# An image-and-text transformer block on one core: maxima by pairs of heads, the maximum inside the key block, a convolution by strips, and routing in three parts

## The chip, the cores and the metric

One core of a Trainium2 chip. The time is that of the device in microseconds (us), the median of the runs. TensorE multiplies (its weights are loaded by instructions of their own, PEld in the tables), VectorE (DVE) and ScalarE (ACT) work element by element, GpSimd (POOL) does some of that and issues DMAs, SyncE (SP) issues the other DMAs.

## What is computed

16 images (256 x 256, three colours) and 16 texts (128 rows of 256). Each image becomes 256 rows by a grey value and two 3x3 edge filters; with the text these are N = 384 tokens of C = 256. Then attention with 16 heads of 16, in a causal window of 64 with a linear bias, and a mixture of 8 experts with the best 2 taken, and a shared expert:

```python
gray = jnp.einsum('bchw,c->bhw', x, w)[:, None]
edge = abs(conv(gray, scharr)).sum(axis=1) / 2          # 2 filters, zero padding
h = jnp.concatenate([edge, txt], axis=1)
h = h + attn(layernorm(h))      # softmax(q k / 4 + slope * (m - n), windowed) v, projected
h = h + ffn(layernorm(h))       # softmax routing, top 2 of 8 experts, plus a shared expert
```

## The kernel before, in words

Attention runs image by image: `images` calls each engine's `body` for images 0 and 1, then a loop with two images in each pass, then the last two. A product in full precision is three f16 matmuls of high and low parts (`mm3`, `*_h` and `*_l`). After all images come the experts by tiles of 256 tokens (56 tiles) and a last pass over the images; they begin at 880 us and the change leaves them alone.

An image has four quads of four heads, one head in each of PSUM banks 0 to 3. `smax` (L516) computes the scores with queries as rows, four row groups of TensorE side by side, and adds `mask_a`; `row_max` (L1156) reduces each row on VectorE, `max_turn` (L532) transposes the maxima, `augment` (L1164) turns them into `aug_r`, and `scores` (L547) computes the scores again with keys as rows, in four steps, the last of which adds bias and minus the maximum through `aug_l` and `aug_r`. `softmax_exp` (L869) exponentiates the four banks on ScalarE, `attend` (L570) multiplies by the values into banks 4 and 5. Other work shares banks 6 and 7 and stands between the quads: the projection of the image before, q and k of the next image (`qk`), its convolution (`conv`, L475), the two normalisations, the gate and its routing (`route`, L1197), the places of the tokens (`places`). The order of each engine is written out by hand in its `body`.

The convolution multiplies two tiles of 128 image rows by band matrices, and the rows across the tiles' edges come as `seam`, which eight small DMAs (`load_seam`, L354) copy after GpSimd has made the low part of the grey values (`gray_low`, L1491). GpSimd also takes in the weights of one expert in each of the first eight images: `weights_split` (L1516) casts them to f16 and subtracts, `weights_in` (L1504) issues the next load, and `gray_low` stands behind both in `body` (L1538):

```python
                ao_low(i, 0)
                if back1:
                    shared_bias(i - 1)
                if e is not None:
                    weights_split(e, e + 1)
                    if more:
                        weights_in(e + 1, e + 2)
                if after_next(i):
                    gray_low(i + 2)
```

## Time and profile before

| | us |
|---|---|
| median of 3 runs (1405.48 to 1411.70) | 1410.33 |
| profiled execution, its own time | 1406.28 |
| its span, first to last instruction | 1404.6 |
| setup, until the first image | 66.3 |
| image 0 | 42.6 |
| images 1 to 7 (with weights) | 356.6 |
| images 8 to 14 | 319.9 |
| image 15 and the last attention product | 46.6 |
| routing of the last images, tables | 48.0 |
| experts and last pass | 524.6 |

The page gives each engine's busy share of the span: TensorE 83%, VectorE 65%, ScalarE 44%, GpSimd 34%. A row of busy times by stretch has the stretch and its length, then the busy time (and number of instructions) of PE, PEld, DVE, ACT and POOL, the granted TensorE clock as a share of full speed, the DMA engines' share and GB/s. A row of the timeline has start, length, engine, line, operation, output <- input, partitions x elements, how many were merged, and in brackets the idle time ahead of it and what ended it; SPq is SyncE's queue. A row of groups has line, engine, operation and form, the count, busy us and mean ns, and idle time ahead.

### The profile page before, as it was taken

To read this page: it belongs to the slowest core of one execution; us is meant where nothing else is said; L and a number is where in the kernel's file an instruction comes from. 1 tells how busy PE (TensorE), PEld (TensorE's weight loads), DVE (VectorE), ACT (ScalarE), POOL (GpSimd) and SP (SyncE) were. 2 spreads that over 40 slices of the span, in tenths; PEclk is the share of its full clock that TensorE was granted. 3 is DMA by queue.
4 is the path that set the end of the run, shared out by engine and by line. 5 is a ranking of instruction groups with operands and counts; after the bars stand their busy time and mean duration, and the time that the engine had idled before them with its cause. 6 is when DMAs were issued, how large, how long until landed. Compare 5 with 4: busy or idle time off the path is not lost.

```text
span 1404.6 us, 43271 instructions
## 1 busy us (share of the span) xinstructions
PE 1172.1 (83%) x15146; PEld 908.5 (65%) x15147; DVE 912.8 (65%) x2335; ACT 619.3 (44%) x1441; POOL 472.1 (34%) x609
## 2 busy tenths in 40 slices
PE   1588787787787888898889860899999999999997
PEld 1356565565565665665666540799999999966665
DVE  5355676676676777776777655466666666657776
ACT  1233442442343344334433320566666666644443
POOL 0333453563573433312332133011111111146665
PEclk8699999999999999999999985899999999999998
DMA  3211212212221121111111013332323232426665
GB/s 128 81 33 59 82 47 78 86 47 81 82 74 54 55 70 47 51 65 60 47 62 40 24 54 119 100 88 78 90 75 90 75 90 75 127 85 215 209 207 168
DMA packets 70612, 119.29 MB, mean 85 GB/s; under 512 B 9362, under 2 KB 49874, under 8 KB 70482
## 3 DMA queue, kind: packets, MB, share of 16 engines
q1 hardware_dynamic: 53618, 67.75, 14.3%
q0 software_dynamic: 16864, 49.60, 11.5%
q8 instruction: 107, 1.75, 0.5%
q14 instruction: 23, 0.19, 0.0%
HBM read 68.88 MB, written 48.23 MB: 83 GB/s over the span
## 4 chain that ended last, share of the span: by engine, by line
PE 53%; issue 14%; DVE 13%; POOL 10%; ACT 4%; SPq 2%; DMA 2%; ACTq 0%; DVEq 0%; POOLq 0%
PE ps L256 13%; PE ps L258 12%; PE ps L257 12%; PE ps L580 5%; POOL w_l L1533 3%; PE ps L528 3%; POOL xs_scratch L1501 2%; ACT prob L874 2%; PE ps L741 2%; DVE mx L1161 1%; POOL w_h L1529 1%; PE ps L559 1%; SPq L364 1%; PE ps L496 1%; PE ps L536 1%
## 5 line engine op out<-in xcount | busy, mean ns | idle before, releaser
L1467 POOL TENSOR_TENSOR one_p<-zero 128x1 f32<-128x1 f32 x114 | 24.0, 211 | 491.8 <-DVE yo L1388 306.6
L256 PE MATMUL ps<-xe_h,w_h 128*128 128x256 f16 (+1 forms) x672 | 184.0, 274 | 1.3 <-issue 0.9
L258 PE MATMUL ps<-xe_h,w_l 128*128 128x256 f16 (+1 forms) x672 | 183.7, 273 | 0.0
L257 PE MATMUL ps<-xe_l,w_h 128*128 128x256 f16 (+1 forms) x672 | 183.7, 273 | 0.0
L1376 DVE TENSOR_TENSOR hT_l<-hs,hT_h 128x256 f16<-128x256 f32 (+3 forms) x216 | 98.0, 454 | 122.2 <-ACT hs L972 118.8
L1161 DVE TENSOR_REDUCE mx<-ps 128x4 f32<-128x768 f32 (+1 forms) x192 | 154.9, 863 | 25.6 <-PE ps L528 24.9
L963 ACT ACTIVATE u<-ps,bias 128x256 f32<-128x256 f32 (+3 forms) x216 | 106.9, 495 | 142.5 <-PE ps L258 141.6
L874 ACT ACTIVATE prob<-ps 128x512 f32<-128x512 f32 x256 | 132.0, 603 | 80.8 <-PE ps L559 80.8
L256 PE MATMUL ps<-w_h,hT_h 128*128 (+3 forms) x480 | 132.1, 275 | 9.2 <-DVE hT_l L1376 9.1
L1369 DVE SCALAR_TENSOR_TENSOR prd<-ps,bias,u 128x256 f32<-128x256 f32 (+3 forms) x216 | 110.2, 510 | 40.8 <-ACT u L963 27.1
L258 PE MATMUL ps<-w_h,hT_l 128*128 (+3 forms) x480 | 131.4, 274 | 0.0
L257 PE MATMUL ps<-w_l,hT_h 128*128 (+3 forms) x480 | 131.3, 273 | 0.0
L971 ACT ACTIVATE hT_h<-prd 128x256 f16<-128x256 f32 (+3 forms) x216 | 94.1, 436 | 36.6 <-DVE prd L1369 36.6
L1599 POOL DMA_INDIRECT yg<-ys_scratch,idxc x96 | 99.6, 1038 | 31.5 <-issue 31.4
L1489 POOL TENSOR_TENSOR aoT_l<-aof,aoT_h 128x384 f16<-128x384 f32 x32 | 29.3, 914 | 224.9 <-ACT aoT_h L887 224.9
L544 PE MATMUL ps<-mask_t,ident_h 128*128 128x192 f16 (+1 forms) x768 | 88.5, 238 | 18.9 <-DVE aug_r L1168 18.8
L1501 POOL DMA_INDIRECT xs_scratch<-xn,idx x96 | 94.0, 980 | 26.8 <-issue 24.4
L483 PE MATMUL ps<-gray_h,band_h 128*128 128x256 f16 x192 | 58.9, 307 | 51.3 <-DMA seam<-gray_l 49.2
L580 PE MATMUL ps<-prob,v_pad 128*32 128x192 f32 (+1 forms) x1536 | 96.2, 319 | 2.1 <-ACT prob L874 2.1
L580 PE MATMUL ps<-prob,ones_v 128*32 128x192 f32 (+1 forms) x1536 | 94.7, 313 | 2.2 <-issue 2.2
L972 ACT ACTIVATE hs<-prd 128x256 f32<-128x256 f32 (+3 forms) x216 | 91.8, 425 | 0.0
L544 PEld LDWEIGHTS ps<-mask_t,ident_h 128*128 128x128 f16 x768 | 59.2, 98 | 37.2 <-DVE aug_r L1168 31.4
(216 smaller groups left out, 3061.2 us busy)
## 6 DMA issues: line engine op xcount, KB each, us to landing
xg<-xs_scratch SPq DMA_DIRECT2D x56, 256.0 KB, 3.0
ys_scratch<-yo POOLq DMA_DIRECT2D x56, 256.0 KB, 2.8
xin<-in_x_dram SPq DMA_DIRECT2D x32, 384.0 KB, 4.0
h_scratch<-h SPq DMA_DIRECT2D x16, 384.0 KB, 2.4
x_scratch<-x SPq DMA_DIRECT2D x16, 384.0 KB, 2.4
x2c<-x_scratch SPq DMA_DIRECT2D x16, 384.0 KB, 3.3
h1c<-h_scratch SPq DMA_DIRECT2D x16, 384.0 KB, 3.1
out_dram<-acc SPq DMA_DIRECT2D x16, 384.0 KB, 2.7
```

What stands on the lines that cost most here:

```text
L256: nc.tensor.matmul(out_ap, lh, rh, start=start, stop=False)
L257: nc.tensor.matmul(out_ap, lh, rl, start=False, stop=False)
L258: return nc.tensor.matmul(out_ap, ll, rh, start=False, stop=stop)
L544: nc.tensor.matmul(ps[:, g, j * SPAN:j * SPAN + w], ident_h[:, :], mask_t[:, 0:w], start=j == 0, stop=False, skip_group_check=True)
L580: last = nc.tensor.matmul(ps[32 * g:32 * g + 32, bank, j * P:j * P + w], lhs, prob[:, q % 2, g, j * SPAN:j * SPAN + w], start=q % 2 == 0 a ...
L874: nc.scalar.activation(prob[:, q % 2, g, :], ps[:, g, :], ACT.Exp).then_inc(s["exp"], 1)
L963: nc.scalar.activation(u3[0:m, o, 0:width], ps[0:m, 2 * o, 0:width], ACT.Identity, bias=bias).then_inc(s[nm + "u3"], 1)
L1161: ins = nc.vector.tensor_reduce(mx[:, t, :].rearrange("p (g r) -> p g r", g=G)[:, :, 0], ps[:, 0:G, at:at + w], AX, ALU.max)
L1369: nc.vector.scalar_tensor_tensor(prd[0:m, o, 0:width], ps[0:m, 2 * o + 1, 0:width], bias, u3[0:m, o, 0:width], ALU.add, ALU.mult).then_inc ...
L1376: nc.vector.tensor_tensor(hT_l[0:m, par, c, 0:width], hs[0:m, o, 0:width], hT_h[0:m, par, c, 0:width], ALU.subtract).then_inc(s[nm + "hl"], 1)
L1501: nc.gpsimd.indirect_dma_start(out=xs_d, out_offset=bass.IndirectOffsetOnAxis(ap=idx[:, t, k:k + 1], axis=0), in_=xn2[:, par, t, :], in_of ...
L1599: nc.gpsimd.indirect_dma_start(out=yg[:, par, t, k, :], out_offset=None, in_=ys_d, in_offset=bass.IndirectOffsetOnAxis(ap=idxc[:, par, t, ...
```

## The change

- **Maxima by pairs:** `smax` computes two heads at a time, `ORDER` puts heads 2 and 3 first, and `row_max` reduces each pair as it comes.
- **Maximum row inside the key block:** the unused 16 rows of each head's 32 in `k_h` take the bias rows (`k_a = k_h * parity + aug_k`, two ScalarE copies in `k_mask` and a GpSimd addition in `k_aug` per half), `aug_r` is `q_l` minus the transposed maxima, and the steps q_l and aug become one. The maxima are f16 and turned by a plain matmul.
- **Order of the scores:** masks and two steps of three heads stand ahead of `augment`; q and k are single-buffered.
- **Strip convolution:** the grey values go to a DRAM tensor and come back as eight blocks of 36 rows, three times, shifted by a column; 108 rows times 32 columns of weights, four output strips.
- **Normalisation on ScalarE**, with scale and minus mean times scale from VectorE.
- **Routing in three parts:** logits and scores in quad 3 of the next image, choice and slots one image later in quad 0, places in quad 1.
- **Converting weight DMAs:** each part of the weights is loaded twice, once as f32 and once as f16, and GpSimd only subtracts, early in the body; its first eight images are written out.

```diff
+ORDER = (2, 3, 1, 0)
-            def load_seam(n):
-                need(sp, s["gray_lo"], n + 1)
...
+            def strips(n):
+                sp.wait_ge(s["gray_lo"], n + 1)
+                for a in range(2):
+                    sp.dma_start(gray_d[a, 1:IMG + 1, :].rearrange("(f p) w -> p f w", p=P), gray_hl[:, a]).then_inc(s["gray_st"], 16)
+                sp.wait_ge(s["gray_st"], 64 + 32 * n + 32)
+                for a in range(2):
+                    for dx in range(3):
+                        line = gray_d[a, 0:DXR, dx:dx + IMG]
+                        src = bass.AP(tensor=line.tensor, offset=line.offset, ap=[line.ap[0], [32 * (IMG + 2), BLK], [1, IMG]])
+                        sp.dma_start(strip[DXR * dx:DXR * (dx + 1), a], src).then_inc(s["strip"], 16)
...
 TensorE
+                pe.wait_ge(s["strip"], 96 * n + 96)
                 for q in filters:
+                    for step, (w, a) in enumerate(((conv_h, 0), (conv_h, 1), (conv_l, 0))):
+                        for b in range(4):
+                            last = nc.tensor.matmul(ps[32 * b:32 * b + 32, FB + f, q * IMG:(q + 1) * IMG], w[0:KR, q, :], strip[0:KR, a, 4 * f + b, :],
+                                                    start=step == 0, stop=step == 2, skip_group_check=True)
...
+            def smax(n, q, pair):
+                need(pe, s["exp"], 16 * n + 4 * q - 2 * pair)
+                heads = range(2 * pair, 2 * pair + 2)
...
+            def masks_and_first(n, q):
+                pe.wait_ge(s["mx"], 8 * n + 2 * q + 1)
+                masks(ORDER[0:2])
+                max_turn(n, q)
+                masks(ORDER[2:3])
+                for step in range(2):
+                    for j in range(T):
+                        for g in ORDER[0:3]:
+                            score(q, g, j, step)
+            def scores(n, q):
+                pe.wait_ge(s["aug"], 4 * n + q + 1)
+                pe.wait_ge(s["k_au"], 2 * n + q // 2 + 1)
+                masks(ORDER[3:4])
+                for j in range(T):
+                    score(q, ORDER[0], j, 2)
+                    score(q, ORDER[3], j, 0)
+                    score(q, ORDER[1], j, 2)
...
 TensorE, body
+                smax(i, 0, 1)
+                smax(i, 0, 0)
                 if back1:
                     attend(i - 1, 3)
                 pe.wait_ge(s["k_lo"], 2 * i + 2)
                 pe.wait_ge(s["q_ev"], 2 * i + 2)
                 value(range(2))
+                masks_and_first(i, 0)
                 value(range(2, T))
+                scores(i, 0)
                 pe.wait_ge(s["vaug"], 2 * i + 2)
                 if not last:
                     conv(i + 1, 0)
                 if back2:
                     position(i - 2)
                     pe.wait_ge(s["pp"], i - 1)
+                if not last:
+                    conv(i + 1, 1)
...
+                scores(i, 2)
                 if not last:
                     pe.wait_ge(s["xTl"], i + 2)
                     qk(i + 1, 2)
                     qk(i + 1, 0)
...
+                if back1:
+                    tail_logits(i - 1)
                 if not last:
                     qk(i + 1, 3)
+                if back1:
+                    pe.wait_ge(s["lgs"], i)
                 if not last:
                     qk(i + 1, 1)
...
 ScalarE, body
                 softmax_exp(i, 1)
                 if not last:
                     root(i + 1, 0)
+                    norm1_rows(i + 1)
                 row_sums(i, 0)
                 if not last:
                     xt_high(i + 1)
+                softmax_exp(i, 2)
                 if back1:
                     root(i - 1, 1)
+                    norm2_rows(i - 1, 1 - par)
                 ao_high(i, 0)
                 if not last:
                     qk_out(i + 1, 0)
                     q_high(i + 1, 0)
+                    k_mask(i + 1, 0)
...
 VectorE, body
                 v_out(i)
                 if back2:
+                    route_choice(i - 2)
+                    slots(i - 2)
+                q_low(i, 0, 1)
...
                 if back2:
                     places(i - 2)
                 if not last:
+                    norm_scale(i + 1, 0)
+                q_low(i, 1, 0)
                 if back1:
                     residual(i - 1, 1 - par)
...
                 normalise(i, 0)
                 if back1:
+                    norm2_stats(i - 1)
                 if not last:
                     xt_low(i + 1)
                 if back1:
+                    norm_scale(i - 1, 1)
+                q_low(i, 1, 1)
                 if not last:
                     k_low(i + 1, 0)
...
                 if back1:
                     x2_low(i - 1)
+                    route_logits(i - 1)
                 if not last:
+                    q_low(i + 1, 0, 0)
                 if after_next(i):
                     to_gray(i + 2)
+                if back1:
+                    route_scores(i - 1)
...
 GpSimd
                     pool.dma_start(dst, src).then_inc(s["w_in"], 16)
+                    pool.dma_start(hi, src).then_inc(s["w_in"], 16)
...
+                k_aug(i, 1)
+                if e is not None:
+                    weights_split(e, e + 1, 0)
                 if back1:
                     ao_low(i - 1, 1)
+                if e is not None:
+                    weights_split(e, e + 1, 1)
+                    if e + 1 < E:
+                        weights_in(e + 1)
                 if not last:
                     plus_bias(i + 1, 1 - par)
                 if back2:
                     scatter(i - 2, par)
                 ao_low(i, 0)
                 if back1:
                     shared_bias(i - 1)
+                if not last:
+                    k_aug(i + 1, 0)
                 if after_next(i):
                     gray_low(i + 2)
```

## Rows read from the trace of the kernel before

**Rows 1.** Busy times by stretch: images 1 to 7, 8 to 14, and two single images.

```profile
108.90:465.50 356.60, 288.33 (x4718) 205.69 (x4714) 241.69 (x615) 137.26 (x280) 171.67 (x224) 0.95 0.21 70
465.50:785.40 319.90, 280.41 (x4765) 203.51 (x4765) 232.07 (x641) 135.85 (x282) 90.04 (x88) 0.99 0.16 55
...
604.40:649.00 44.60, 39.19 (x671) 28.55 (x667) 33.36 (x92) 19.35 (x41) 12.60 (x12) 1.00 0.17 58
649.00:696.70 47.70, 41.15 (x691) 29.70 (x691) 33.45 (x92) 19.45 (x42) 12.60 (x12) 0.96 0.16 55
```

**Rows 2.** Timeline around image 7: GpSimd, SyncE's queue, TensorE.

```profile
406.52 2.77 POOL L1529 CAST w_h<-stage 128x352 f16<-128x352 f32 x7
409.85 6.64 POOL L1533 TENSOR_TENSOR w_l<-stage,w_h 128x352 f16<-128x352 f32 x7
416.69 2.78 POOL L1514 DMA_DIRECT2D stage<-in_L_ffn_w_dram  x4
419.48 1.16 POOL L1493 TENSOR_TENSOR gray_l<-xin,gray_h 128x512 f16<-128x512 f32 x1
...
420.66 1.40 SPq L364 DMA_DIRECT2D seam<-gray_h  x2
...
427.24 0.39 PE L483 MATMUL ps<-gray_h,band_h 128*128 128x256 f16 x1 [4.96 <-DMA seam<-gray_l]
```

**Rows 3.** Timeline of quad 1 of image 12: TensorE, VectorE, ScalarE.

```profile
616.66 0.50 PE L524 MATMUL ps<-k_h,q_h 32*128 32x128 f16 x12
...
618.08 0.53 PE L580 MATMUL ps<-prob,v_pad 128*32 128x192 f32 x8
...
618.99 2.41 DVE L1161 TENSOR_REDUCE mx<-ps 128x4 f32<-128x512 f32 x3
...
621.46 0.55 PE L536 MATMUL ps<-ident,mx 128*128 128x128 f32 x3
...
622.13 0.56 DVE L1168 TENSOR_TENSOR aug_r<-aug_c,ps 128x384 f16<-128x384 f16 x1 [0.73 <-PE ps L536]
...
625.27 2.07 ACT L874 ACTIVATE prob<-ps 128x512 f32<-128x512 f32 x4
...
627.56 0.40 PE L524 MATMUL ps<-k_h,q_h 32*128 32x128 f16 x12
```

**Rows 4.** Groups of instructions by form: VectorE, ScalarE, GpSimd.

```profile
L1161 DVE TENSOR_REDUCE mx<-ps 128x4 f32<-128x768 f32 x128 | 116.1, 950 | 0.0
...
L971 ACT ACTIVATE hT_h<-prd 128x256 f16<-128x256 f32 x112 | 46.0, 411 | 12.4 <-DVE prd L1369 12.4
...
L1477 POOL TENSOR_TENSOR hp<-h,pb 128x768 f32<-128x768 f32 x16 | 29.1, 1818 | 40.8 <-DVE h L1091 23.9 <-DVE h L1180 16.7
...
L1514 POOL DMA_DIRECT2D stage<-in_L_ffn_w_dram x32 | 22.0, 698 | 1.8 <-issue 1.8
```

**Rows 5.** Timeline of TensorE in the convolution at full clock, image 12.

```profile
619.96 0.28 PE L483 MATMUL ps<-gray_h,band_h 128*128 128x256 f16 x1
...
620.29 0.27 PE L483 MATMUL ps<-gray_h,band_h 128*128 128x256 f16 x1
```

**Rows 6.** Busy times of two parts of VectorE's order: the choice, the statistics.

```profile
616.15:618.62 2.47, 2.47 (x47) 1.82 (x48) 2.14 (x10) 1.11 (x3) 0.91 (x1) 1.00 0.02 7
623.30:624.77 1.47, 1.47 (x57) 1.07 (x45) 1.40 (x8) 0.00 (x0) 0.00 (x0) 1.00 0.00 0
```

**Rows 7.** DMA issues: count, KB each, median us from issue to landing.

```profile
h_scratch<-h SPq DMA_DIRECT2D x16, 384.0 KB, 2.4
```

**Rows 8.** Timeline of VectorE: the same operation beside GpSimd's split and alone.

```profile
411.40 1.22 DVE L1083 SCALAR_TENSOR_TENSOR xin<-xin 128x512 f32<-128x512 f32 x1
...
645.79 0.69 DVE L1083 SCALAR_TENSOR_TENSOR xin<-xin 128x512 f32<-128x512 f32 x1
```

**Rows 9.** Timeline of TensorE: the first convolution and the last projection.

```profile
40.53 0.37 PE L483 MATMUL ps<-gray_h,band_h 128*128 128x256 f16 x1 [18.40 <-DMA seam<-gray_l]
...
838.64 0.39 PE L256 MATMUL ps<-projT_h,aoT_h 128*128 128x256 f16 x1 [1.10 <-DVE counts L1253]
```

More of the change, by code:

```diff
@@ L532, in max_turn, with masks @@
             def max_turn(n, q):
-                pe.wait_ge(s["mx"], 4 * n + q + 1)
+                pe.wait_ge(s["mx"], 8 * n + 2 * q + 2)
                 for t in range(T):
-                    last = nc.tensor.transpose(ps[:, 0, t * P:(t + 1) * P], mx[:, t, :], ident[:, :])
+                    last = nc.tensor.matmul(ps[:, 0, t * P:(t + 1) * P], mx[:, q % 2, t, :], ident_h[:, :], start=True, stop=True)
                 last.then_inc(s["mxT"], 1)
-            def masks(heads, tiles):
+            def masks(heads):
                 for g in heads:
-                    for j in tiles:
+                    for j in range(T):
                         w = min(SPAN, N - j * P)
@@ L545, in masks, with score @@
                                          skip_group_check=True)
-            def scores(n, par, q, j):
-                if 0 < j < T - 1:
-                    masks(range(G), (j,))
+            def score(q, g, j, step):
                 c, pr = q // 2, q % 2
@@ L686, in body @@
                     qk(i + 1, 2)
-                scores(i, par, 2, 1)
-                scores(i, par, 2, 2)
-                if not last:
                     qk(i + 1, 0)
-                smax(i, par, 3)
+                smax(i, 3, 1)
+                smax(i, 3, 0)
                 attend(i, 2)
@@ L1204, in then, with route_logits @@
                     dve.wait_ge(s["rt"], RT * n + k[0])
+                return then
+            def route_logits(n):
+                then = routing(n, 0)
                 dve.wait_ge(s["lg"], n + 1)
@@ L1209, in route, with route_scores @@
                 nc.vector.tensor_tensor(lgs[:, :, :], lg, per_tile(rmax[:, :], E), ALU.subtract).then_inc(s["lgs"], 1)
+            def route_scores(n):
+                then = routing(n, 1)
                 dve.wait_ge(s["rexp"], n + 1)
@@ L1222, in route, with route_choice @@
                 then(ins)
+            def route_choice(n):
+                then = routing(n, 6)
                 then(nc.vector.tensor_tensor(cmp2[:, :, :, :], cmp2[:, :, :, :],
@@ L1245, in then, with slots @@
                     dve.wait_ge(s["idx"], (PP + 1) * n + k[0])
+                return then
+            def slots(n):
+                then = placing(n, 0)
                 dve.wait_ge(s["pos"], n + 1)
@@ L1541, in body @@
                 if back2:
                     scatter(i - 2, par)
-                if not last:
-                    plus_bias(i + 1, 1 - par)
                 ao_low(i, 0)
```

467 lines of the change are left out of this document (210 added, 257 removed).

## Prediction

> **What bounds the kernel now.** I read the busy times by stretch first: attention is one stretch per image, and the two kinds of image stand out. Images 1 to 7, during which a set of expert weights is split, take 356.6 us together, 50.9 each; images 8 to 14, without that, take 319.9, 45.7 each, and alternate between 44.6 and 47.7 because the loop jumps back every second image [rows 1]. TensorE is busy 39 to 41 us and VectorE 33.4 of those 45.7, so neither is full: the image is a chain. Then I read the timeline of one weighted image [rows 2]. GpSimd subtracts weights until 416.5, issues four loads until 419.5, and only then makes gray_l; SyncE issues eight seam DMAs from 420.66 (four rows like the one shown), and TensorE stands 4.96 us at the convolution until 427.24, after which it starts at the lower clock (granted share 0.95 over that stretch, 0.99 without weights). That is the difference between 50.9 and 45.7.
>
> The third view is the timeline of one quad of heads in an unweighted image [rows 3]. The steps follow one another: both score products for the maxima 616.66 to 618.08; row maxima on VectorE 618.99 to 621.40 (0.9 late, since it was in the routing); transposes; augment 622.13 to 622.69; scores; four exponentials 625.27 to 627.34; next quad 627.56. All four banks must be exponentiated before a new maximum is begun, so ScalarE's 2.07 and VectorE's 2.41 never overlap.
>
> The stretch after attention (from 880 us on) is not touched, nor are its loads: I cost it at nothing.
>
> **The change, part by part.** I work out one image as four quads, from the end of one augment to the end of the next, with rows' durations.
>
> *Pairs.* The maxima of heads 2 and 3 need only two exponentials, those of 0 and 1 the other two. The row operations go from three a quad (2.41) to four (2 x 1.27, by the 0.95 of the 768-element form [rows 4] and some 0.4 for 256): 0.13 more. The products run with two row groups at a time in place of four: 1.6 in place of 1.42. *Maximum in the key block:* one score step of four disappears, the transposes become f16, and masks and two score steps of three heads run while VectorE augments. After the augment some 0.75 is left before the first exponential, against 2.6 in [rows 3] (the last started at 625.27). New work: ScalarE's two masked copies per half (0.56 each, like other 128x384 copies, estimate from the 0.41 of a 128x256 one [rows 4]) and a GpSimd addition of 768 elements, 1.82 by the 128x768 row [rows 4], twice an image; both have a quad of slack.
>
> *Convolution.* A matmul of 256 columns takes 0.11 now (three from 619.96 to 620.29 [rows 5]), 40 of them 4.4 an image. The new one has 12 groups of four 32-column tiles. In the attention product eight fp32 tiles of 128x32 take 0.35 to the next row [rows 3], four at a time by that; for f16 I take 0.11 a group, 1.3 an image; were they one at a time it would be 5.3. *Normalisation on ScalarE* takes three operations of a 128x256 tile off VectorE twice an image (1.1 in all), and puts three of 0.41 [rows 4] on ScalarE behind the exponentials. *Routing in three parts* leaves 2.5 of choice [rows 6] and 0.65 of slots in quad 0; logits and scores, as much again, go to quad 3.
>
> Then the quads. **Quad 0:** after the augment the value matmuls and scores last 2.0 (exponentials 1.5 to 3.6); VectorE does normalise, v_out to 1.95, choice to 4.4, slots to 5.05; TensorE waits there for `pp`, convolves 0.7, and makes the maxima until 6.65 and 7.45; row maxima 6.7 to 9.2 beside the attention product; transposes 10.1, augment 10.75. **Quad 1:** projection 1.25 to 3.25, VectorE statistics 1.5 [rows 6], places, then the new wait: the scale needs ScalarE's root, which is now behind the exponentials (2.9), so scale ends 4.55, residual 6.1, row maxima 8.6, augment 9.5. **Quad 2:** statistics stand ahead of xT_low, so qk starts at 3.0; ScalarE does root, three normalisations (to 5.85), ao_high and only then k_h (6.85). VectorE waits for it 1.8 us and begins row maxima at 7.5; augment 10.9. What is queued behind that wait is the whole of quad 3. **Quad 3:** x2_low, logits, gray (1.8 to 4.65), scores 6.6, k_low 7.2, row maxima 9.7, augment 10.6. Sum 41.75. Before, the same four come to 44.6. The jump back costs 1.85 every second image (VectorE has no idle time left there), 0.9 on average: 42.65.
>
> *Strips.* gray_l is ready 6.5 us after quad 3's augment. Now come two stores to DRAM, a wait for their landing (2.4 for 384 KB [rows 7]; I take 2.4 for these 132 KB), six loads of 36 partitions issued at 0.5 to 0.65 each (the seam DMAs took 0.7 [rows 2]), and the last landing, some 2 by the same 2.4: 8 to 9.4 us where the seam took 6.6. The convolution wants it 12.65 after that augment and has 1.3 of slack before `pp`: 0.6 to 2 us late, and on the jump not at all. I take 0.6: 43.3 an image. 7 x (45.7 - 43.3) = 17 us.
>
> *Weights.* The converting DMAs remove seven casts (2.8 [rows 2]) and the gates from GpSimd and add four issues of 0.7 [rows 4]; the split, 6.6 [rows 2], moves to quad 0, ahead of ao_low, of plus_bias and of the scatter. GpSimd has some 30 us of work in an image, and the latest user, the projection in quad 1, has 4 us to spare; gray_l is no longer behind it. So the 4.96 stall and the lower clock go. But the split now runs beside VectorE's choice. VectorE's gray took 1.22 an operation beside the split and 0.69 alone [rows 8]: each such meeting costs half a us or more. The split's four instructions last up to 1.9 (two at a time were 0.95 each); bounds 0 and 4.5 a weighted image (all five instructions of GpSimd in that quad met in turn); I take 2.0: 45.3. 7 x (50.9 - 45.3) = 39 us. The Trainium skill, SBUF — State Buffer, section "SBUF: two separate sides", calls the shared port pair an exclusive lock held for the whole instruction; [rows 8] agree with that, and longer instructions would then block longer, so by the page the cost would be the upper bound and the sum 17 us higher. The 2.0 does not rest on it.
>
> *Ends.* Images 0 and 15 gain 2.4 each as above, 5. At the start the convolution waited for its seams until 40.53 and ran 7.4 us, mostly at the lower clock [rows 9]; strips come 2.2 later and take 2.6 for 7.4: 2.5 less; the shorter filter chain frees VectorE about a us earlier, which the weights' transposes then hide. At the end choice stands first, so the projection, at 838.64 [rows 9], comes 2.9 earlier (the 5 us of routing ahead of it are 2.5 by then), less 0.5 for the normalisation: 2.4.
>
> Sum: 17 + 39 + 5 + 2.5 + 2.4 = 66. The profiled execution took 1406.3 (span 1404.6): 1340. The median of the runs is 4 higher, so 1344.
>
> **Rivals.** *Everything hidden (faster).* If strips come in time, the split and VectorE do not meet and the jump is covered, an image is 41.75: 7 x 4 + 7 x 9.2 + 10 = 102, so 1308. For it: VectorE has 11 us of waits an image that it can use [rows 1], 33.4 busy of 44.6; against it: GpSimd and VectorE did meet in the old trace. *Strips late (slower).* The round trip through DRAM, on TensorE's path ahead of the convolution, has a budget of about 7.5 us after gray_l. Each us over it costs 14 images, 14 us, and the lower clock after the stall besides. The forecast has a trip of 8; the sign turns where it takes 12.8 (1344 + 14 x 4.8 = 1411), and at 14 the time is 1428. For it: 884 KB in 512-byte pieces, while the seams were 1.5 KB each; against it: 384 KB lands in 2.4 [rows 7]. *The strip tiles do not run side by side.* Then convolution is 5.3 an image for 1.3, 2 in each half; the second half is on quad 0's path whole, the first past its slack by 0.7: 2.7 x 15 = 40, so 1384. Against it: the attention rows. *The chain stays as it was:* only the weight stall goes, 7 x 5.2 = 36, and 1370.
>
> **How the numbers follow.** Forecast 0.55; hidden 0.2; strips late 0.12, of which half ends slower than before and half at some 1380; tiles in a row 0.06; chain stays 0.07. Faster by over 0.5% (what a measurement of this kernel can tell) 0.91, within 0.5% 0.03, slower 0.06. The forecast's own range is 1320 to 1366: strips up to 2 us late, the meeting from 0 to 4.5. With the hidden case (1308, less 10 for its own error) and the tiles in a row, 8 in 10 lie in 1298 to 1384.
>
> **What would show it.** In the new profile: images with weights within 3 us of those without; no wait of TensorE for gray_l, and one for the strips below 2 us; VectorE waiting for k_h in quad 2; twelve convolution groups of 0.11; VectorE over 80% busy in attention. Images of 46 us without weights would make the pairs wrong, convolution at 5 us the tiles, a TensorE wait of over 3 us at the strips the round trip.

## The result, and the profile after

The forecast was 1344 us. The kernel after takes 1417.79 (median; 1410.74 to 1426.87), the kernel before 1410.33 beside it: a ratio of 1.006 (95% interval 1.004 to 1.0081), slower by 0.6 per cent where a gain of 66 us was forecast. The profiled execution of after has a span of 1416.1, of before 1404.6.

Four lines of the page of after: the span, the busy time, share and count of each engine, the granted clock in 40 slices, and the shares of the chain that ended last by line.

```profile
span 1416.1 us, 42300 instructions
PE 1190.5 (84%) x14506; PEld 906.4 (64%) x14507; DVE 876.9 (62%) x2308; ACT 699.9 (49%) x1601; POOL 501.0 (35%) x561
PEclk8698888889788889888888985799999999999998
PE ps L259 12%; PE ps L261 11%; PE ps L260 11%; DMA strip<-gray_scratch 6%; PE ps L592 5%; DMA gray_scratch<-gray_hl 4%; PE ps L484 3%; PE ps L526 3%; SPq L367 2%; PE ps L552 2%; PE ps L542 2%; ACT prob L890 2%; POOL xs_scratch L1543 2%; DVE mx L1165 2%; PE ps L735 2%
```

The way of the strips through DRAM now stands in the chain with 12% of the span (6% loads, 4% stores, 2% their issue), and the clock is mostly at 0.8 to 0.9 all through attention. The waits of TensorE in after (us in all, times, longest) say where:

```profile
PE ps L484 <- DMA strip<-gray_scratch: 74.5, 16, 21.4
PE ps L484 <- DVE counts L1270: 13.4, 13, 2.0
PE ps L522 <- issue: 12.6, 5, 2.6
```

21.4 of the 74.5 is the first one, in the setup; the other 53 us are in the images, 1.6 to 5.7 in each. Busy times by stretch of after (columns as in [rows 1]): images 1 to 7 and 8 to 14, here from the end of quad 0's augment to the same point seven images later, then three pieces of one quad 0.

```profile
104.30:463.10 358.80, 300.79 (x4473) 206.95 (x4464) 226.83 (x628) 171.42 (x350) 169.36 (x167) 0.85 0.38 99
463.10:810.30 347.20, 295.87 (x4479) 204.82 (x4473) 225.96 (x642) 170.66 (x349) 109.52 (x97) 0.87 0.24 71
612.10:614.70 2.60, 2.37 (x47) 1.91 (x48) 1.66 (x4) 0.00 (x0) 0.08 (x1) 1.00 0.47 127
614.70:619.20 4.50, 0.50 (x15) 0.30 (x8) 2.36 (x11) 2.46 (x5) 0.91 (x1) 0.73 0.99 217
619.20:627.00 7.80, 6.85 (x90) 4.02 (x93) 3.44 (x11) 1.19 (x2) 0.00 (x0) 0.50 0.20 65
```

In the same stretches before has 358.9 and 318.1 (clock 0.95 and 0.99, as in [rows 1]). So the images with weights gained nothing, those without lost 29 us, and setup, image 0, image 15 and the tail gave 17.5 back. The timeline of that quad 0 shows one trip of the strips:

```profile
607.43 1.18 POOL L1535 TENSOR_TENSOR gray_hl<-xin,gray_hl 128x512 f16<-128x512 f32 x1 [5.21 <-ACT gray_hl L917]
608.63 1.69 SPq L361 DMA_DIRECT2D gray_scratch<-gray_hl  x2
...
612.08 2.61 SPq L367 DMA_DIRECT2D strip<-gray_scratch  x6
614.93 0.37 SPq L338 DMA_DIRECT2D h<-in_txt_dram  x1
615.49 0.96 SPq L333 DMA_DIRECT2D xin<-in_x_dram  x2
...
619.19 0.62 PE L484 MATMUL ps<-strip,conv_h 108*32 108x256 f16 x8 [4.00 <-DMA strip<-gray_scratch]
...
621.94 0.62 PE L484 MATMUL ps<-strip,conv_h 108*32 108x256 f16 x8 [0.95 <-DVE counts L1270]
...
623.35 0.61 PE L522 MATMUL ps<-k_h,q_h 32*128 32x128 f16 x6
```

From gray_lo (608.61) 3.5 us pass until the stores have landed and the loads can be issued, 2.6 while they are issued, and 4.5 more until the last has landed: 10.6 us, during the last 4.5 of which the DMA engines are busy at 0.99 and move 217 GB/s. TensorE stands 4.00 us, and afterwards it runs at half the clock (0.50, 1.2 GHz) for 7.8 us: the 12 convolution groups, the score products and most of the attention product. Once the loads of x run beside the last strips, the same engines move 337 GB/s, so 217 is not what they can do:

```profile
618.60:619.60 1.00, 0.41 (x11) 0.30 (x15) 0.00 (x0) 0.00 (x0) 0.00 (x0) 0.50 1.08 337
```

The table gives all runs. Quads go from the end of one augment to the end of the next, as in the prediction, and are means of the rows of `augment` in each trace (quad 0 of images 1 to 7, quads of images 8 to 13; q3j is quad 3 with the loop's jump). The stretches are the two above (the forecast's are those of before less the 39 and 17 us of its sum); the clock is that of the second.

| run | median us | ratio to before (95%) | images 1-7 | 8-14 | clock | q0, weights | q0 | q1 | q2 | q3 | q3j |
|---|---|---|---|---|---|---|---|---|---|---|---|
| before | 1410.3 | | 358.9 | 318.1 | .99 | 18.2 | 12.7 | 9.95 | 10.9 | 11.3 | 14.1 |
| forecast | 1344 | | 320 | 301 | | | 10.75 | 9.5 | 10.9 | 10.6 | 12.45 |
| after | 1417.8 | 1.006 (1.004-1.008) | 358.8 | 347.2 | .87 | 17.5 | 16.8 | 9.3 | 11.8 | 11.2 | 14.2 |
| e2 kept strips | 1365.2 | .971 (.969-.973) | 331.8 | 316.2 | .95 | 13.8 | 12.9 | 9.3 | 11.2 | 11.2 | 14.1 |
| e1 grey early | 1356.6 | .965 (.963-.966) | 323.7 | 315.9 | .93 | 13.7 | 13.4 | 9.3 | 11.2 | 10.0 | 14.4 |
| e3 old convolution | 1381.0 | .983 (.980-.986) | 339.7 | 323.6 | .98 | 14.9 | 13.7 | 9.3 | 11.5 | 11.2 | 14.1 |
| e6 wide packets | 1427.7 | 1.015 (1.013-1.017) | 358.9 | 354.7 | .85 | 17.9 | 17.4 | 9.3 | 12.1 | 11.1 | 14.0 |
| e5 loads behind | 1412.3 | 1.000 (.996-1.004) | 354.1 | 337.1 | .90 | 17.1 | 15.4 | 9.3 | 11.7 | 11.2 | 14.1 |
| e11 half the bytes | 1378.7 | .979 (.977-.981) | 341.7 | 326.8 | .91 | 15.5 | 13.7 | 9.3 | 11.8 | 11.2 | 14.0 |
| e13 32 rows | 1387.7 | .986 (.981-.991) | 343.4 | 330.6 | .92 | 15.6 | 14.4 | 9.3 | 11.4 | 11.2 | 14.1 |
| e12 stall filled | 1396.5 | .993 (.991-.995) | 344.6 | 337.0 | .96 | 14.7 | 14.6 | 9.3 | 11.5 | 11.2 | 17.0 |
| e10 counts wait filled | 1337.8 | .952 (.950-.955) | 311.1 | 307.0 | .97 | 11.6 | 11.7 | 9.3 | 11.6 | 10.0 | 14.1 |
| e8 grey early, wait used | 1311.6 | .930 (.928-.933) | 307.1 | 292.9 | .98 | 10.8 | 9.8 | 9.3 | 11.4 | 10.0 | 14.5 |
| e9 the same, four images a pass | 1299.5 | .924 (.923-.926) | 295.4 | 289.5 | .97 | 10.9 | 9.8 | 9.3 | 11.6 | 10.0 | 14.6 |
| e4 weights alone, on before | 1382.8 | .982 (.980-.985) | 328.8 | 318.8 | .99 | 13.5 | 12.7 | 9.95 | 10.9 | 11.3 | 14.1 |

So the row of after that is wrong is quad 0; the others are within 0.9 us of the forecast, but for the jump.

### The profile page after: what moved, and what is told of

It reads as the page before. It is cut to its first block, busy times and chain, and to the rows that moved or that the text cites. A ratio compares the mean times of both kernels' runs of the same rounds, so it can differ in the third digit from the quotient of the medians.

```text
span 1416.1 us, 42300 instructions
## 1 busy us (share of the span) xinstructions
PE 1190.5 (84%) x14506; PEld 906.4 (64%) x14507; DVE 876.9 (62%) x2308; ACT 699.9 (49%) x1601; POOL 501.0 (35%) x561
## 3 DMA queue, kind: packets, MB, share of 16 engines
q0 software_dynamic: 25216, 54.46, 14.1%
## 4 chain that ended last, share of the span: by engine, by line
PE 54%; DVE 11%; DMA 11%; issue 8%; ACT 5%; POOL 5%; SPq 3%; DVEq 0%; ACTq 0%; POOLq 0%
PE ps L259 12%; PE ps L261 11%; PE ps L260 11%; DMA strip<-gray_scratch 6%; PE ps L592 5%; DMA gray_scratch<-gray_hl 4%; PE ps L484 3%; PE ps L526 3%; SPq L367 2%; PE ps L552 2%; PE ps L542 2%; ACT prob L890 2%; POOL xs_scratch L1543 2%; DVE mx L1165 2%; PE ps L735 2%
## 5 line engine op out<-in xcount | busy, mean ns | idle before, releaser
L1502 POOL TENSOR_TENSOR one_p<-zero 128x1 f32<-128x1 f32 x88 | 16.7, 190 | 339.4 <-DVE yo L1423 305.4
L1165 DVE TENSOR_REDUCE mx<-ps 128x4 f16<-128x768 f32 x128 | 122.0, 953 | 0.0
L484 PE MATMUL ps<-strip,conv_h 108*32 108x256 f16 x512 | 38.0, 395 | 87.9 <-DMA strip<-gray_scratch 74.5
L592 PE MATMUL ps<-prob,v_pad 128*32 128x192 f32 (+1 forms) x1536 | 107.6, 358 | 1.3 <-ACT prob L890 1.3
L1519 POOL TENSOR_TENSOR hp<-h,pb 128x768 f32<-128x768 f32 x16 | 29.2, 1827 | 219.7 <-DVE h L1185 204.8
L592 PE MATMUL ps<-prob,ones_v 128*32 128x192 f32 (+1 forms) x1536 | 103.0, 344 | 0.0
L526 PE MATMUL ps<-mask_a,ident_h 128*128 128x192 f16 (+1 forms) x768 | 93.6, 268 | 0.0
L1173 DVE TENSOR_TENSOR aug_r<-q_l,ps 128x384 f16<-128x384 f16 x64 | 35.5, 554 | 87.8 <-PE ps L534 87.8
```

Of the source, the lines that this page charges most:

```text
L526: last = nc.tensor.matmul(ps[:, g, at:at + hi - lo], ident_h[:, :], mask_a[:, head_of(q, g), SPAN - hi + lo:], start=False, stop=True, ski ...
L592: last = nc.tensor.matmul(ps[32 * g:32 * g + 32, bank, j * P:j * P + w], lhs, prob[:, q % 2, g, j * SPAN:j * SPAN + w], start=q % 2 == 0 a ...
L1165: nc.vector.tensor_reduce(out[:, 1:T], ps[:, g:g + 2, P:P + 2 * SPAN].rearrange("p g (t w) -> p t g w", t=2), AX, ALU.max).then_inc(s["mx" ...
```

## The experiments

**Theory:** the strips land some 4 us after TensorE wants them, and the half clock after the stall costs as much again. **Rivals:** the rest of the change (pairs, masked copies, new order) costs it, or the loads of x behind the strips make them late.

**e1, grey values one quad earlier.** On VectorE `to_gray` moves from quad 3 to quad 2; `gray_high` and the strips move up with it.

```diff
 VectorE
                 q_low(i, 1, 1)
+                if after_next(i):
+                    to_gray(i + 2)
                 if not last:
                     k_low(i + 1, 0)
...
 ScalarE
+                if after_next(i):
+                    gray_high(i + 2)
                 softmax_exp(i, 3)
...
 SyncE
+                if after_next(i):
+                    strips(i + 2)
                 if back1:
                     store(i - 1)
```

> The kernel after, with the grey values of image i+2 made one quad earlier: VectorE's to_gray stands in quad 2 ahead of k_low, ScalarE's gray_high ahead of the last quad's exponentials, SyncE's strips ahead of its stores of h1 and x2. Theory (the strips' round trip of 10.6 to 11.1 us ends 2 to 5.7 us after TensorE wants it, and the stall brings half the clock for some 8 us): TensorE's waits for strips go (74.5 us in all in the kernel after, below 25 here), the granted clock in images 1 to 14 rises from 0.84-0.88 to over 0.95, an image takes 43 to 45 us in place of 50.5, and the time is 1417.8 - 15 x 6.5 = 1320 (1300 to 1345). Rival (the rest of the change, pairs, masked copies, order on VectorE, costs it): the waits for strips go, but other waits take their place, images stay over 48 us and the time over 1380.

The time is 1356.6, 61 us less than after and less than before. TensorE's waits in e1:

```profile
PE ps L484 <- DVE counts L1270: 27.4, 13, 2.6
PE ps L484 <- DMA strip<-gray_scratch: 25.3, 7, 21.5
```

The strips' wait is 3.8 us without the first one. But the images took 45 to 46, not 43 to 45, the time missed its range, and the clock rose only to 0.93: the wait for `counts` (`pp` in the code) doubled to 27.4. It had been partly hidden behind the late strips (0.95 us in the quad of after shown above, 1.8 in e1).

**e2, a convolution that waits for no strips,** while all stores and loads go on. It reads two strips of image 0, kept in a tile of their own (`strip_k`), so its result is that of wrong rows.

```diff
-                pe.wait_ge(s["strip"], 96 * n + 96)
+                pe.wait_ge(s["kept"], 96)
...
-                            last = nc.tensor.matmul(..., strip[0:KR, a, 4 * f + b, :],
+                            last = nc.tensor.matmul(..., strip_k[0:KR, a, b % 2, :],
```

> The kernel after, but every convolution reads a few strips of image 0, which are kept in a tile of their own; the stores and loads of every image's strips go on as before, and nobody waits for them (so the convolution is that of wrong rows). This takes the wait alone away, and leaves the traffic. Theory: as with the grey values made earlier, images of 43 to 45 us, clock over 0.95, 1320 (1300 to 1345). Rival (rest of the change): over 1380. If the DMA traffic itself disturbs other work, this run stays above the one with early grey values minus its own stall; if the two agree within 10 us, the lateness is all that the strips cost.

The time is 1365.2, 20 us above its range; quad 0 is 12.9 in every image from 8 to 13. The traffic goes on and still 53 us are gained, within 9 us of e1 (its `to_gray` is still in quad 3: 11.2 for 10.0), so the lateness is what the strips cost, not their traffic. Images 8 to 14 of e2 by stretch:

```profile
433.80:750.00 316.20, 276.42 (x4479) 196.20 (x4473) 229.93 (x642) 169.53 (x349) 109.52 (x97) 0.95 0.27 78
```

316.2 for 347.2: **31 us for the lateness**, where the forecast had 0.6 an image, 4. TensorE is busy 276.4 us in place of 295.9 with the same 4479 matmul records: 19 of the 31 us are slower work, 12 are idle time. (The profiled execution of e2 is 7 us below its median, so the 58 us that both stretches gain are some 53 by the medians.) But 316.2 is hardly better than before's 318.1, so some 15 us of the forecast were lost in something else.

**e3, the old convolution in the new kernel** (bands, seams and their setup as before).

```diff
-            def strips(n):
+            def load_seam(n):
...
-                pe.wait_ge(s["strip"], 96 * n + 96)
+                pe.wait_ge(s["gray_lo"], n + 1)
+                pe.wait_ge(s["seam"], 128 * n + 128)
```

> The kernel after with the old convolution put back (band matrices, seams by eight small DMAs, their setup), all else of the change kept. The seam's trip took 6.6 us in the kernel before, some 4 less than the strips' 10.6 to 11.1, so it lands up to 1 us late or in time, and the convolution takes 4.4 in place of 1.3 us at full clock. Theory (the trip is the cause): TensorE's waits at the convolution below 25 us in all, images of 45.5 to 47.5, time 1350 (1330 to 1375). Rival (the rest of the change): images over 48.5 and 1395 or more.

The time is 1381.0, 37 us less than after, six above the range: images without weights took 46.2, as expected, those with weights 48.5. Here the convolution does not wait for its input, so the trace shows when it is wanted:

```profile
675.76 1.17 POOL L1557 TENSOR_TENSOR gray_hl<-xin,gray_hl 128x512 f16<-128x512 f32 x1 [5.21 <-ACT gray_hl L925]
...
683.83 0.28 PE L488 MATMUL ps<-gray_hl,band_h 128*128 128x256 f16 x1 [0.30 <-DVE v_pad L1162]
```

6.9 us after gray_lo (676.93), and 9.7 to 10.0 in images behind a jump. The strips' trips in images 8 to 14 of after are 10.6 to 12.6 us, 11.2 on average: about 4 us late in the one kind and 1.6 to 3 in the other. The old trip is in time, and the longer old convolution is paid for it.

**e6, e5, e11 and e13: what the trip is made of.** e6 puts high and low rows side by side, so that 1028-byte pieces in three loads do for 512-byte pieces in six.

```diff
-                for a in range(2):
-                    for dx in range(3):
-                        line = gray_d[a, 0:DXR, dx:dx + IMG]
+                for dx in range(3):
+                    line = gray_d[0:DXR, 0, dx:dx + IMG]
```

> The kernel after with high and low rows side by side in DRAM, so that a piece of the strips is 1028 bytes and 864 pieces in three DMAs do for 1728 of 512 bytes in six; the same bytes, the same order otherwise. Theory, with the transfer as the mis-sized term of the trip: three issues less (1.3 us) and the last landing 3 us after the last issue for 4.5: trip 8 to 8.5 us for 10.6 to 11.1, the TensorE waits fall from 74.5 to some 35, and the time by 2.7 us and part of the lost clock an image: 1370 (1345 to 1395). If bytes, not pieces, or the loads of x beside them set the landing: only the issues are saved, trip over 9.3, time over 1395.

The theory's first form fell: the loads are issued in 1.2 us for 2.6, and yet the strips land 11.1 to 12.0 us after gray_lo in images 8 to 14, 11.6 on average, no earlier than in after, and the time is 1427.7, against 1370 expected. Half as many pieces in half as many loads do not bring the landing forward.

e5 holds the loads of text and x until the strips are there.

```diff
             def load_txt(n):
...
+                if not (isinstance(n, int) and n == 0):
+                    sp.wait_ge(s["strip"], 96 * n + 96)
                 sp.dma_start(h[:, 2, :], txt[n]).then_inc(s["txt_in"], 16)
```

> The kernel after, with SyncE waiting for the strips' landing before it issues the loads of the text and of x, which stand right behind them. Theory (the trip's last part is bound by bytes: 884 KB at some 217 GB/s are 4.1 us, and the 0.4 MB of other loads that went in the same 7.1 us cost 1.9 more): strips land 1.5 to 2 us sooner, TensorE's waits fall from 74.5 to 45 to 55 us, and the time to 1390 (1375 to 1402). If the loads behind don't share the engines with the strips: waits as they were, 1412 or more.

Trips of 10.1 to 11.5 us in images 8 to 14, 10.5 on average: 0.6 less, not 1.5 to 2. The time of 1412.3 (1395.9 to 1417.5) is above the expected range and not clear of after's 1417.8 (1410.7 to 1426.9). The loads behind the strips are a small part of it. With the strips alone on their way, the DMA engines are busy at 0.92 and move 206 GB/s (one us of e5's quad 0):

```profile
607.00:608.00 1.00, 0.00 (x0) 0.00 (x0) 0.90 (x6) 1.00 (x3) 0.00 (x0) 1.00 0.92 206
```

e11 loads half the bytes.

```diff
-                for a in range(2):
+                for a in range(2 if isinstance(n, int) and n == 0 else 1):
...
-                pe.wait_ge(s["strip"], 96 * n + 96)
+                pe.wait_ge(s["strip"], 48 * n + 96)
```

> The kernel after, with half the strips' bytes: the three loads of the low part are made for image 0 alone, and later convolutions read those of image 0 for the low part (so its small term is that of another image). Pieces stay at 512 bytes. Theory (bytes set the landing): 442 KB are 2 us at 217 GB/s for 4.1, and three issues of 0.42 are saved, so the trip is 7.3 to 8.5 us for 10.6 to 11.1, the TensorE waits in the loop nearly go (below 35 us in all with the first), and the time comes near that of the run that waits for no strips: 1372 (1360 to 1385). Rival (a fixed latency of the way through DRAM): trip over 9.5, time over 1400.

Trips of 7.8 to 8.9 us where TensorE waited, 8.4 on average, and 1378.7. It has half the pieces and loads too, but these alone changed nothing for the better in e6: the bytes do set the landing (the waits, 40.2 us in all, fell a little less than expected).

e13 loads 32 rows of each block for 36, a ninth less.

```diff
-                        line = gray_d[a, 0:DXR, dx:dx + IMG]
+                        rows = DXR if isinstance(n, int) and n == 0 else 32
+                        line = gray_d[a, 0:rows, dx:dx + IMG]
...
-                        sp.dma_start(strip[DXR * dx:DXR * (dx + 1), a], src).then_inc(s["strip"], 16)
+                        sp.dma_start(strip[DXR * dx:DXR * dx + rows, a], src).then_inc(s["strip"], 16)
```

> The kernel after, with 32 rows in each strip load in place of 36 (rows 32 to 35 of the blocks are loaded for image 0 alone, and later convolutions read those of image 0 there). Bytes fall by a ninth, 884 to 786 KB; pieces and loads stay. Theory A (bytes alone set the landing, by the 217 GB/s seen while the strips land): the trip falls by some 0.45 us, from 10.6-11.1 to 10.2-10.7, the time by 5 to 10 us: 1408 to 1414. Theory B (36 rows are spread over 12 of the 16 DMA engines, 32 over all; DMA: Bandwidth & Descriptors in the Trainium skill, section Why a DMA increments its semaphore by 16 and not by 1, has the rule): 49 KB an engine in place of 74, a third less of the 4 us that the bytes take, 1.4 us: trip 9.1 to 9.7, waits for strips below 60 us in all, time below 1400.

Trips of 9.2 to 10.9 us in images 8 to 14, 10.0 on average, 1.1 less than in after; waits of 54.0 us for 74.5; and 1387.7, 30 us less. A ninth of the bytes is 0.45 us of 4.1, so theory A is out; waits and time are as B has them, and the trip is 0.3 above B's range. The semaphore updates in the traces show how the loads are spread: in after the 96 loads raise the strips' semaphore 1248 times, 13 each, once 0.5 us after the issue and twelve times while the data land; in e13 1518 times, which is 13 for each of the six loads of 36 rows (image 0) and 16 for each of the other 90. The rule of the Trainium skill (DMA: Bandwidth & Descriptors, section Why a DMA increments its semaphore by 16 and not by 1), by which a DMA runs on the largest number of engines, up to 16, that divides the outermost dimension of both its sides (here the rows), agrees with that. With the strips alone on their way e13 moves 243 GB/s in the row below, against 206 in e5's row above (218 at most in one us of that trip):

```profile
687.50:688.50 1.00, 0.00 (x0) 0.00 (x0) 0.93 (x5) 1.00 (x3) 0.00 (x0) 1.00 1.04 243
```

That is more, but not B's third more, and which engines stood idle no run shows.

**e8, the wait for the counts used.** e1, and the second half of the convolution stands behind the next score products.

```diff
                 if back2:
                     position(i - 2)
-                    pe.wait_ge(s["pp"], i - 1)
-                if not last:
-                    conv(i + 1, 1)
                 smax(i, 1, 1)
                 smax(i, 1, 0)
+                if back2:
+                    pe.wait_ge(s["pp"], i - 1)
+                if not last:
+                    conv(i + 1, 1)
                 attend(i, 0)
```

> The run with early grey values, and besides the second half of the convolution moved behind the two score products for quad 1's maxima, so that TensorE has work where it waited 1.8 to 2.6 us for the counts (27.4 us in all) and did the products after that at half the clock. Theory (that wait and the half clock after it are what quad 0 still has over the 10.75 us of the prediction): quad 0 falls from 12.9 to 13.9 us to 10.5 to 11.5, the granted clock rises over 0.95, and the time is 1356.6 - 14 x 2.4 = 1323 (1312 to 1335). Rival (VectorE's routing bounds quad 0, TensorE only waits for it): quad 0 over 12.5, time over 1348.

The time is 1311.6, just below the range; quad 0 is 9.8 in every image from 8 to 13, less than the forecast's 10.75, and the clock 0.98. The two forms of quad 0, in e1 ahead of and after the wait (image 13, where the quad lasts 13.9), then in e8 whole:

```profile
657.20:662.70 5.50, 3.13 (x71) 2.27 (x63) 4.60 (x18) 2.96 (x6) 0.91 (x1) 0.90 0.86 291
662.70:669.60 6.90, 6.90 (x96) 4.17 (x97) 3.42 (x6) 0.60 (x1) 0.00 (x0) 0.59 0.02 4
...
625.30:635.20 9.90, 8.97 (x196) 6.55 (x187) 8.48 (x26) 3.55 (x7) 0.91 (x1) 1.00 0.51 169
```

In e1 TensorE is busy for the whole 6.9 us behind the wait, at 0.59 of the clock, after 2.4 us of idle time ahead of it.

**e10, the same wait filled with work that nobody reads.** e1, nothing moved.

```diff
                     position(i - 2)
+                    pe.wait_ge(s["exp"], 16 * i + 2)
+                    for _ in range(20):
+                        nc.tensor.matmul(ps[:, 2, 0:C], ident_h[:, :], qkvT_h[:, 0, 0:C], start=True, stop=True, skip_group_check=True)
                     pe.wait_ge(s["pp"], i - 1)
```

> The run with early grey values, but in the wait for the counts (1.8 to 2.6 us ahead of the second half of the convolution) TensorE does 20 matmuls of 256 columns whose result nobody reads, some 2.1 us at full clock; nothing is moved. It separates the wait from the clock after it. Theory (the half clock after the wait is what costs, not the wait): the second half of the convolution and the score products run at full clock, quad 0 falls from 12.9 to some 11, and the time is 1356.6 - 14 x 2 = 1329 (1318 to 1340). Rival (the order itself costs, the products stand behind a wait): quad 0 stays at 12.5 or more, time over 1350.

The time is 1337.8: 19 us less than e1 for 2.3 us more work in an image. Quad 0 is 11.7 for 13.4, and the clock behind the wait stays full:

```profile
644.60 2.34 PE L661 MATMUL ps<-qkvT_h,ident_h 128*128 128x256 f16 x20
646.87 0.40 PE L484 MATMUL ps<-strip,conv_h 108*32 108x256 f16 x8
...
646.90:652.70 5.80, 5.80 (x127) 4.28 (x126) 3.52 (x8) 0.60 (x1) 0.00 (x0) 1.00 0.01 3
```

So the wait for the counts has two prices: the half clock after it (1.7 us on average, by e10) and the time itself (1.9 more, by e8).

**e12, the stall at the strips filled likewise.** The kernel after, with 38 such matmuls ahead of the convolution.

```diff
                 if not last:
+                    for _ in range(38):
+                        nc.tensor.matmul(ps[:, FB, 0:C], ident_h[:, :], qkvT_h[:, 0, 0:C], start=True, stop=True, skip_group_check=True)
                     conv(i + 1, 0)
```

> The kernel after, with 38 matmuls of 256 columns whose result nobody reads (4.1 us at full clock) ahead of the wait for the strips in every image; nothing else is changed. In images without the loop's jump ahead (strips some 4 us late) they fill the stall; in the others (1 to 1.6 us late) they add up to 3 us. Theory (part of the 5.6 us that a late strip costs is the half clock after the stall, which lasts some 8 us): quad 0 of the first kind falls from 18.5 to 16 to 16.8, of the second stays at 15.5 to 17, and the time is 1395 to 1412. Rival (the stall alone costs): no quad 0 falls, the second kind rises by 2 to 3, time over 1425.

The time is 1396.5: 4.3 us of useless work in every image make the kernel after 21 us faster. In images without a jump ahead the convolution starts 11.0 to 11.4 us after gray_lo, as in after (10.6 to 11.3), but the 7.9 us behind the stall now run at full clock, against 0.50 in the same image of after above:

```profile
596.70 4.32 PE L657 MATMUL ps<-qkvT_h,ident_h 128*128 128x256 f16 x38
600.95 0.40 PE L484 MATMUL ps<-strip,conv_h 108*32 108x256 f16 x8
...
601.00:608.90 7.90, 6.95 (x160) 5.09 (x159) 4.66 (x13) 1.20 (x2) 0.00 (x0) 1.00 0.13 41
```

Quad 0 is 14.6 for 16.8. Where no jump stands ahead (images 9, 11 and 13) it was 16.7 to 18.6 and is 14.3 to 16.2: of the 15 us that these three lost to e2's 12.9, 9 come back with the clock, so the larger part was the clock, not the stall. Behind a jump it fell as well, from 15.5 to 16.3 to 14.3, but there the jump's own quad takes more. What was not expected: the quad with the jump rose from 14.2 to 17.0, and TensorE's waits for issue from 12.6 us (5 times) to 21.8 (10 times, two at each jump).

**e4, the weights' part alone, on the kernel before.**

```diff
                     pool.dma_start(dst, src).then_inc(s["w_in"], 16)
+                    pool.dma_start(hi, src).then_inc(s["w_in"], 16)
...
+                if e is not None:
+                    weights_split(e, e + 1, 0)
                 if back1:
                     ao_low(i - 1, 1)
```

> The kernel before with one part of the change alone: weights loaded twice by DMA (as f32 and as f16), GpSimd only subtracting, and that early in its body, with its first eight images written out. In the kernel before, quad 0 of an image with weights lasts 16.6 to 19.4 us from augment to augment, without weights 12.6 to 12.8: 5 us an image. Theory (the stall behind the split is all of that): quad 0 of images 1 to 7 falls to 12.6 to 14.5, 7 x 5 = 35 us, 1372 (1364 to 1382). If the eight converting loads or the split beside the routing cost as much as the stall did, the time stays above 1392.

The time is 1382.8, just above the range; images 1 to 7 take 328.8 for 358.9, quad 0 with weights 13.5 for 18.2, TensorE waits for gray_l in no image any more. Image 0 is 3 us longer. This part of the change is good for 26 us by itself; in the kernel after, images 1 to 7 are no shorter than before (358.8 for 358.9), so all of it is swallowed by the strips, which come late there too.

**e9, four images in a pass of the loop** for TensorE, VectorE and ScalarE; otherwise e8.

```diff
-            with eng.Fori(1, B // 2 - 1) as u:
-                body(2 * u, 0, True, True, False)
-                body(2 * u + 1, 1, True, True, False)
+            with eng.Fori(0, (B - 4) // per) as u:
+                for k in range(2, 2 + per):
+                    body(per * u + k, k % 2, True, True, False)
```

> The run with early grey values and the filled wait, with TensorE, VectorE and ScalarE taking four images in a pass of their loop in place of two, so that they jump back 2 times in place of 5 between images 2 and 13, and leave the loop once in either. The quad with a jump lasts 14.5 to 16.0 us, without 10.0. Theory (each jump costs 4.5 to 6 us, and only the jumps of these three engines): three jumps fewer, 1311.6 - 3 x 5 = 1297 (1291 to 1304). Rival (longer loop bodies cost as much elsewhere, or SyncE's and GpSimd's own jumps, which stay, hold the others up): over 1307.

The time is 1299.5, 12 us less than e8: the quads that lost their jump went from 14.5-16.0 to 10.0, the two that kept it stayed at 14.3 and 14.6. It is the fastest of all versions, 7.6% below before.

## Why the prediction was wrong

**Strips: the step that failed.** The forecast put the trip at 8 to 9.4 us against a budget of 7.5, so 0.6 late. The budget was near: in e3 TensorE asks for the convolution 6.9 us after gray_lo, where the forecast has 6.15 and 1.3 of slack. The trip was 10.6 to 12.6, 11.2 on average. The terms of the one shown above: stores and their landing 3.5 (forecast 2.4 for the landing), issues 2.6 (3 to 3.9), last landing 4.5 (2). The last was taken from [rows 7], where 384 KB land in 2.4 us, though the six loads carry 884 KB. It goes by the bytes (half of them, e11: trip 8.4) and by the way in which 36 rows are spread (32, e13: 10.0). At the 206 GB/s of the strips alone (e5) 884 KB are 4.3 us, part of them beside the issues. The page of before has a rate near that, in its last slices:

```profile
GB/s 128 81 33 59 82 47 78 86 47 81 82 74 54 55 70 47 51 65 60 47 62 40 24 54 119 100 88 78 90 75 90 75 90 75 127 85 215 209 207 168
```

By its highest, 215, the bytes are 4.1 us. That the two agree is luck: a slice is a mean over 35 us, here of the experts, and in a single us of before the engines moved 384:

```profile
419.00:420.00 1.00, 0.77 (x10) 0.45 (x7) 0.84 (x2) 0.00 (x0) 1.00 (x2) 1.00 0.98 384
```

With 4.1 for the 2 of the last landing the forecast's own trip is 10 us and more, the rival "strips late".

**The price of a late microsecond.** That rival was given one us an image for each us over the budget, "and the lower clock after the stall besides", which was not worked out; its sign was to turn at a trip of 12.8. It turned at 11.2, with the loss of the next paragraph in it. (The range was narrow besides: its upper end, 1366, has either the strips 2 us late or the meeting at 4.5, and both together come to 1381.) Of the 31 us that images 8 to 14 lost to late strips, 19 are slower work (e2): 7.8 us at 0.50 of the clock behind the stall in after, 7.9 at 1.00 in e12. [Rows 2] and [rows 1] had shown it in small (4.96 us of stall, and a clock of 0.95 for 0.99 over the stretch).

**Quad 0 besides.** In e2, with no late strips, it is 12.9 and not 10.75. The sum had TensorE waiting for `pp` until 5.05 and then convolving 0.7 and making the maxima at full clock. In e1 and e2 that wait ends 5.5 after the augment, 0.45 later than summed, and what comes behind it runs at a lower clock. In the image of e1 shown above, at 0.59, the second half of the convolution takes 1.4 us, the maxima 3.0 and the attention product 2.5. In e10, at full clock, the quad is 11.7, and 0.4 of that is filler that runs on past the wait. So of the 2.1 us an image that are missing, 15 in images 8 to 14, about 1.6 are the clock and 0.45 the later end of the wait. It is the same step as above: a wait of TensorE was priced by its length.

**The other quads** were near: 9.3 for 9.5, 11.2 (e2) for 10.9, 11.2 for 10.6. VectorE's wait for k_h in quad 2 is there, 2.1 us for 1.8:

```profile
646.37 0.62 DVE L1153 SCALAR_TENSOR_TENSOR k_l<-ps,bq,k_h 128x384 f16<-128x384 f32 x1 [2.12 <-ACT k_h L867]
```

The convolution's tiles do run side by side: 0.11 us a group at full clock, 6 groups from 628.00 to 628.67 in e8; that rival is out. The jump costs 3.0 in after and 4.5 in e8 for 1.85: in images 8 to 13 its quad lasts 14.0 to 14.6 in every run but e12, however short the others are. Of the signs that the prediction named, VectorE over 80% busy failed as well: it is 65% over images 8 to 14 of after.

**Weights.** 5.2 an image were expected from the stall. e4 gained 30 of these 36 us in images 1 to 7. The meeting of split and VectorE was taken at 2.0; in e8 quad 0 of most images with weights is 11.05, 1.2 more than without (the 10.8 of the table has image 1 in it, which has no choice). One such meeting, in e8:

```profile
329.89 1.19 POOL L1567 TENSOR_TENSOR w_l<-stage,w_h 128x512 f16<-128x512 f32 x1
...
330.18 0.92 DVE L1271 TENSOR_TENSOR counts<-counts,chosen_n 128x8 f16<-128x8 f16 x1
331.02 1.10 DVE L1148 SCALAR_TENSOR_TENSOR q_l<-qs,parity,q_h 128x384 f16<-128x384 f32 x1
```

An operation of 0.17 us ends at 331.10, with GpSimd's at 331.08: this agrees with the Trainium skill (SBUF — State Buffer, section "SBUF: two separate sides"), by which one of the two holds the port pair for its whole instruction and the other waits. Only this operation and the next (1.10 for 0.62) were held up; others beside the split had their usual length. So the cost was 1.2, neither the 2.0 taken nor the upper bound of 4.5 that the prediction drew from the page.

**Ends.** 9.9 us were forecast, 17.5 came: the first augment of image 0 ends at 64.9 for 71.0 (6 us, 2.5 forecast), and 5 us are gained behind the last image.

In sum, over images 1 to 14: forecast 621 us, after 706. Of these 85, strips are 27 + 31 by e2, less the 8 forecast: 50. Quad 0 without them is 2.1 over the forecast in images 8 to 14 and, with the cheaper meeting, 1.0 in images 1 to 7 (13.8 for 10.75 + 2): 22. The other 13 are quad 3 (0.6 an image), quad 2 (0.3) and the jumps, less quad 1. "Everything hidden" (1308) was in reach, with the order of e8.

## What to carry to other kernels

Cost a trip through DRAM by its three terms, and the last by its bytes, over a rate that the trace shows for transfers of the same form: not by another transfer's landing time, and not by a mean over a slice of the page. Look at how many rows a load has: 32 landed sooner than 36 by more than their bytes. Cost a wait of TensorE with the slow clock behind it, which here about doubled the price of waits of 2 and of 4 us; move independent matmuls into it, and where there are none, try matmuls that nobody reads. When a change moves the time little, look for the one quad or stage that got longer: here quad 0 went from 12.7 to 16.8 us while setup and ends gained 17.5, and moving a producer one stage earlier and one convolution behind two products brought 106 us.

## What the runs showed of the hardware that was not expected

- Useless matmuls in a stall made the kernel faster by 21 us (e12) and 19 us (e10).
- Half as many pieces of twice the size landed no earlier: the strips in 1028-byte pieces and three loads 11.6 us after gray_lo on average, in 512-byte pieces and six loads 11.2 (e6). No run here shows why.
- 32 partitions in place of 36 took 1.1 us off the trip, more than twice what their bytes explain, and 30 us off the time (e13). A load of 36 raises its semaphore twelve times as its data land, one of 32 sixteen times.
- A jump back of the loop costs 3.0 to 4.5 us of the quad where it falls, and with 38 more matmuls in the loop TensorE waits for issue twice at each jump, 21.8 us in all for 12.6 (e12). The Trainium skill (Runtime: NRT & Kernel Launch, section Instruction fetch mechanics) says that a taken branch out of the fetched window waits for a fetch; the 2.4 to 2.7 us of idle `issue` at each jump in after would fit that, though no run here shows a fetch, and e9 took three jumps away for 12 us.
